# Zero columns between the heads of a pair in v, in a perceiver layer on 8 cores

### What does this kernel compute?

```python
q = (x @ wq.T).reshape(B, L, NH, HD)
k = (memory_tokens @ wk.T).reshape(B, M, NH, HD)
v = (memory_tokens @ wv.T).reshape(B, M, NH, HD)
attn = jnp.einsum('blhd,bmhd->bhlm', q, k) * scale
attn = jnp.where(memory_mask[:, None, None, :], attn, -jnp.inf)
attn = jax.nn.softmax(attn, axis=-1)
out = jnp.einsum('bhlm,bmhd->blhd', attn, v).reshape(B, L, C)
out = out @ wo.T
gate = jax.nn.sigmoid(x @ wg.T)
return gate * out
```

### What was edited?

v is held with 16 zero columns between the two heads of each pair: [head, zeros, head]. A product takes 32 of these 48 columns as weights, the first head with the zeros behind it or the zeros with the second head behind them, and only the 32 columns of that head's attention weights. The four products of a pair (two halves of the context rows, two heads) add up in the same 32 PSUM columns. A PV step has 32 products of 32 columns in place of 16 of 64. ScalarE's copy of v writes into the wider layout, GpSimd zeroes the middle columns once, and B_comb has one addition per part in place of two masked ones; the masks go from the table.

```diff
@@ -252,7 +250,7 @@
         cx = sb("cx", [P, B, 2, LM])
         cT = [sb("cTh", [P, 2, CT_RING, LM], F32R), sb("cTl", [P, 2, CT_RING, LM], F32R)]
         kk = sb("kk", [P, 2, B, LKP])
-        vv = sb("vv", [P, V_RING, 2, D])
+        vv = sb("vv", [P, V_RING, 2 * NH // HP, 3, HD])
         vend = sb("vend", [P, 2, B])
         mask8 = sb("mask8", [P, B, LK], U8)
         mbias = sb("mbias", [P, B, LK], BF16)
...
@@ -452,6 +450,7 @@
             g_.memset(mean16[:, :], 1.0 / D).then_inc(W_mean, 1)
             g_.memset(bits[:, :], ROOT_BITS).then_inc(W_one, 1)
             g_.memset(xf[:, D:D + 1], AM_FLOOR).then_inc(W_one, 1)
+            g_.memset(vv[:, :, :, 1, :].rearrange("p v n e -> p (v n) e"), 0.0).then_inc(W_one, 1)
             pool.wait_ge(W_set, 1)
 
             def root(n, ready, count, src, v, r, mul, add, s_v, s_r):
...
@@ -608,7 +607,8 @@
                     act.wait_ge(A_vp, g + 1)
                     if g >= V_RING:
                         act.wait_ge(A_pv, g - V_RING + 1)
-                    copy(vv[:, g % V_RING, :, :], xb(f"V{g}")[:, :].rearrange("p (c e) -> p c e", c=2)).then_inc(A_v, 1)
+                    copy(vv[:, g % V_RING, :, 0:3:2, :], xb(f"V{g}")[:, :].rearrange("p (n h e) -> p n h e", h=HP, e=HD)
+                         ).then_inc(A_v, 1)
                 elif k == "EXP":
                     g, r = step[1], step[2]
                     act.wait_ge(A_ttr, 4 * g + r + 1)
...
@@ -849,13 +849,9 @@
                     dve.wait_ge(B_e1, 2 * n)
                     if t:
                         dve.wait_ge(B_wp, t)
-                    ops = (xb(f"PV{t * BT + BT - 1}") if part else o_ps)[:, 0:2 * (b1 - b0) * 64].rearrange("p (b c) -> p b c", c=64)
+                    ops = (xb(f"PV{t * BT + BT - 1}") if part else o_ps)[:, 0:2 * (b1 - b0) * S].rearrange("p (b q) -> p b q", q=S)
                     mine = oT[t][:, b0:b1, :, :].rearrange("p b m q -> p (b m) q")
-                    v.scalar_tensor_tensor(out=mine, in0=ops[:, :, 0:S], scalar=tab[:, C_EVEN:C_EVEN + 1], in1=mine,
-                                           op0=ALU.mult, op1=ALU.add).then_inc(B_oe, 1)
-                    dve.wait_ge(B_oe, 2 * t + part + 1)
-                    v.scalar_tensor_tensor(out=mine, in0=ops[:, :, S:2 * S], scalar=tab[:, C_ODD:C_ODD + 1], in1=mine,
-                                           op0=ALU.mult, op1=ALU.add).then_inc(B_oT, 1)
+                    v.tensor_tensor(mine, ops, mine, ALU.add).then_inc(B_oT, 1)
                     dve.wait_ge(B_oT, 2 * t + part + 1)
                     for m in range(2):
                         v.tensor_tensor(oTs[t][:, m, b0:b1, :], oT[t][:, b0:b1, m, :],
...
@@ -1240,13 +1236,18 @@
                     to, slot = (xb(use), 0) if b == BT - 1 else (o_ps, b)
                     if b == BT - 1:
                         free(step)
+                    if g == 0:
+                        pe.wait_ge(W_one, 4)
                     for m in range(2):
+                        at = (2 * slot + m) * S
                         for c in range(2):
-                            for r in range(NR):
-                                at = (2 * slot + m) * 64
-                                pair = NR * m + r
-                                last = mm(to[RG * r:RG * (r + 1), at:at + 64], vv[:, g % V_RING, c, RG * pair:RG * (pair + 1)],
-                                          pt[:, g % 2, c, r * P + m * 64:r * P + (m + 1) * 64], start=(c == 0), stop=(c == 1))
+                            for h in range(HP):
+                                for r in range(NR):
+                                    pair = c * NH // HP + NR * m + r
+                                    q0 = r * P + m * 64 + h * S
+                                    last = mm(to[RG * r:RG * (r + 1), at:at + S],
+                                              vv[:, g % V_RING, pair, h:h + 2, :].rearrange("p h e -> p (h e)"),
+                                              pt[:, g % 2, c, q0:q0 + S], start=(c == h == 0), stop=(c == h == 1))
                     last.then_inc(A_pv, 1)
                 elif k == "B_rx":
 
```

More of the change, by code:

```diff
@@ L80 @@
 H_N = H_GAIN + NH
-C_EVEN = 0
-C_ODD = C_EVEN + 1
-C_CAUS = C_ODD + 1
+C_CAUS = 0
 C_M4 = C_CAUS + S
@@ L337, in perceiver @@
             sig(f"Q_{n}") for n in ("mv", "v", "r", "hn", "hTp", "hT", "qp", "qh", "bd"))
-        (B_rx, B_e1, B_oe, B_oT, B_oTs, B_wp, B_x1, B_mv, B_v, B_r, B_xTp, B_xTs) = (
-            sig(f"B_{n}") for n in ("rx", "e1", "oe", "oT", "oTs", "wp", "x1", "mv", "v", "r", "xTp", "xTs"))
+        (B_rx, B_e1, B_oT, B_oTs, B_wp, B_x1, B_mv, B_v, B_r, B_xTp, B_xTs) = (
+            sig(f"B_{n}") for n in ("rx", "e1", "oT", "oTs", "wp", "x1", "mv", "v", "r", "xTp", "xTs"))
         (B_qp, B_qs, B_sq, B_ss, B_nr, B_yg, B_srg, B_ra, B_rc, B_rr, B_vrp, B_vb) = (
@@ L1426, in shape_table @@
     t[p, C_ROW + p % S] = 1
-    t[:, C_EVEN] = (p // HD) % 2 == 0
-    t[:, C_ODD] = (p // HD) % 2 == 1
     t[:, C_CAUS:C_CAUS + S] = np.where(np.arange(S)[None, :] <= (p % S)[:, None], 0.0, -NEG)
```

### What does the profiler show before the change?

How to read it: one execution, slowest core, us unless ns; L and a number is a source line. 1 busy time by engine, 2 the same in 40 slices (tenths; PEclk the granted TensorE clock), 3 DMA queues, 4 the chain that set the end, 5 groups by cost and what they waited for, 6 DMA issues and landing times.

```text
span 98.5 us, 2858 instructions; the slowest of 8 cores (96.8 to 98.5 us)
## 1 busy us (share of the span) xinstructions
PE 93.2 (95%) x1047; PEld 73.7 (75%) x1047; DVE 76.2 (77%) x249; ACT 68.4 (69%) x176; POOL 39.8 (40%) x74
## 2 busy tenths in 40 slices
PE   5998999979999999999998999998997999879997
PEld 4686978877968867956987799775576777749866
DVE  0056559499999988589987898797999999867951
ACT  3417678599999999979996999780457342465160
POOL 4005389417999992620074424130694000330000
DMA  2999999998400000000000000000000000000011
GB/s 35 194 266 306 284 318 283 329 343 297 178 16 3 0 0 7 0 0 7 0 3 0 0 7 0 7 3 0 7 0 3 0 0 0 7 0 0 0 52 55
DMA packets 3997, 7.41 MB, mean 75 GB/s; under 512 B 400, under 2 KB 1808, under 8 KB 3984
## 3 DMA queue, kind: packets, MB, share of 16 engines
q1 hardware_dynamic: 3696, 6.71, 21.8%
q10 hardware_dynamic: 288, 0.52, 2.4%
HBM read 6.97 MB, written 0.26 MB: 73 GB/s over the span
## 4 chain that ended last, share of the span: by engine, by line
PE 51%; DVE 15%; DMA 12%; issue 9%; SPq 6%; ACT 4%; POOL 3%; DVEq 0%; POOLq 0%
DMA traw<-in_L_attn_w_proj 12%; PE x_ps L1107 11%; PE x_ps L1230 7%; PE o_ps L1408 6%; SPq L373 6%; PE o_ps L1248 3%; PE x_ps L1339 3%; PE x_ps L1222 3%; PE x_ps L1326 2%; PE x_ps L1354 2%; PE x_ps L1268 2%; POOL mbias L473 2%; PE x_ps L1208 2%; PE x_ps L1417 2%; PE x_ps L1388 1%
## 5 line engine op out<-in xcount | busy, mean ns | idle before, releaser
L1408 PE MATMUL o_ps<-blank 128*128 128x256 bf16 x128 | 16.9, 273 | 0.0
L615 ACT ACTIVATE pr<-pr,nb 128x257 f32<-128x257 f32 x32 | 16.3, 517 | 0.4 <-DVE nb L812 0.3
L812 DVE CUSTOM_DVE_ANT_0 pr<-x_ps,mbias 128x257 f32<-128x257 f32 x32 | 12.3, 416 | 2.2 <-PE x_ps L1222 1.5
L1408 PEld LDWEIGHTS o_ps<-blank 128*128 128x128 bf16 x128 | 12.2, 98 | 2.0 <-issue 0.2
L1230 PE MATMUL x_ps<-head,pr 128*128 128x128 f32 x64 | 9.1, 278 | 0.5 <-ACT pr L615 0.5
L419 POOL TENSOR_TENSOR cTl<-cx,cTh 128x512 fp32r<-128x512 f32 x6 | 8.3, 1382 | 2.9 <-ACT cTh L540 2.9
L1230 PEld LDWEIGHTS x_ps<-head,pr 128*128 128x128 f32 x64 | 7.0, 141 | 2.3 <-ACT pr L615 1.6
L540 ACT ACTIVATE pt<-x_ps 128x512 f32<-128x512 f32 x12 | 7.2, 606 | 0.1
L1107 PE MATMUL x_ps<-wvTh,cTh 128*128 128x256 f32 x32 | 7.1, 302 | 0.0
L515 POOL TENSOR_TENSOR spread<-rst,tab 128x128 f32<-128x128 f32 x8 | 5.5, 690 | 3.8 <-DVE rst L834 3.7
L540 ACT ACTIVATE cTh<-cx 128x512 fp32r<-128x512 f32 x8 | 5.1, 642 | 2.5 <-DMA cx<-in_ctx 2.5
(11 more groups left out here) (209 smaller groups left out, 238.2 us busy)
## 6 DMA issues: line engine op xcount, KB each, us to landing
cx<-in_ctx SPq DMA_DIRECT2D x7, 256.0 KB, 13.0
fraw<-in_L_ffn_w SPq DMA_DIRECT2D x2, 704.0 KB, 11.3
fraw<-in_L_ffn_w SPq DMA_DIRECT2D x1, 768.0 KB, 12.9
traw<-in_L_attn_w_qkv SPq DMA_DIRECT2D x1, 384.0 KB, 8.2
mask<-in_mask_BxS_bk SPq DMA_DIRECT2D x1, 257.0 KB, 8.4
fraw<-in_L_xattn_wk ACTq DMA_DIRECT2D x1, 256.0 KB, 3.6
cx<-in_ctx ACTq DMA_DIRECT2D x1, 256.0 KB, 5.9
xq<-in_x SPq DMA_DIRECT2D x2, 128.0 KB, 6.5
```

What stands on the lines that cost most here:

```text
L615: sc.activation(pr[:, g % P_RING, r, :], pr[:, g % P_RING, r, :], ACT.Exp, bias=nb[:, g, r:r + 1], scale=-1.0, accum_out=st[:, g, r:r + 1] ...
L812: v.tensor_tensor_reduce(out=pr[:, g % P_RING, r, :], in0=xb(f"S{g}", r)[:, 0:LK], in1=mbias[:, g, :], scale=1.0, scalar=0.1 * NEG, op0=AL ...
L1408: mm(o_ps[:, 0:D], blank[:, 0:P], blank[:, :], start=True, stop=True)
```

### How fast was the old version?

| what | value |
|---|---|
| time, median of 3 runs (lowest to highest) | 100.37 us (100.26 to 100.48) |
| time of the profiled execution | 100.52 us |
| its span on the slowest core (core 7) | 98.5 us |
| spans of the 8 cores | 96.8 to 98.5 us |
| TensorE matmul busy | 93.2 us (95%) |
| TensorE weight load busy | 73.7 us (75%) |
| VectorE busy | 76.2 us (77%) |
| ScalarE busy | 68.4 us (69%) |
| GpSimd busy | 39.8 us (40%) |
| chain of waits, TensorE's share | 51% |
| chain of waits, VectorE's share | 15% |

### What did the forecast say?

The prediction took TensorE to bound the kernel where the change acts: 100.37 us, plus 2.0 for the eight PV steps, minus 0.2 for VectorE's masked pairs, gives 102.2 us; range 100.1 to 104.3.

### Faster or slower?

Run time went up by 3.4%.

| | before | after |
|---|---|---|
| time, median of 4 runs (lowest to highest) | 100.31 us (100.23 to 100.48) | 103.68 us (103.0 to 104.51) |
| ratio, 95% interval | | 1.0337 (1.0244 to 1.0431) |
| time of the profiled execution, span of its slowest core | 100.52 us, 98.5 us | 103.0 us, 100.9 us |
| TensorE records: products, weight loads | 1047, 1047 | 1303, 1303 |
| first PV record to the core's last instruction, median of 8 cores | 72.56 us | 75.23 us |

The change made the kernel 3.4% slower. The last three rows are differences of start times of the trace, taken on each core; the part ahead of the first PV step hangs on when the inputs land and is left out of them.

What follows compares the result with a forecast made beforehand.

Steps and rivals of the forecast that it cites:

- TensorE bounds these stretches and passes added time on: All eight PV steps stand on the chain of waits, TensorE's work on both sides; added time passes on almost whole.
- the term for the PV steps: Eight products of attention weights with v: 16 records per column group take 0.70 us for 0.45, adding 2.0 us in eight.
- 44 ns for a short record in one column group: In the PV steps, short records don't shrink with their columns; at 44 ns each, 0.25 us more a step.
- a step with weights of the same shape and 68 columns: Products of the second block, 128x32 weights, done group after group: 1.40 us for 32 records, 44 ns each.
- rows whose weights or column numbers were not those of these steps: Profile rows: 128x32 weights with 68 columns, 44 ns a record; 128x128 weights with 8 columns, 111 ns.
- 0.2 us off for the masked pairs: On VectorE each of four masked pairs becomes one add; only the last, near the chain's end, counts, saving 0.2 us.
- Zeroing on GpSimd: Zeroing the middle columns of v comes early in the kernel and costs nothing.

### Why the prediction came near for another reason

The measured time, 103.68 us, lies in the range, 1.5 us above the forecast. That TensorE bounds these stretches and passes added time on, held. The step that failed is the term for the PV steps, the products of the attention weights with v.

- **What shorter records cost.** The forecast took 44 ns for a short record in one column group, from a step with weights of the same shape and 68 columns, and so 0.25 us more a step, 2.0 us in the eight steps. That was mis-sized: a step went from 0.58 to 0.69 us, 0.11 more, 0.9 in eight. Two steps in a row went from 1.03 to 1.29 us, so 64 more records take 0.60 us, 9.4 ns each or 38 ns in one column group, where a record of 64 columns took 14. Records do shrink with their columns here, though not by half. The forecast held that they do not, from rows whose weights or column numbers were not those of these steps.
- **What was not in the sum: the supply of instructions.** The main cause of the slower time is that TensorE ran out of instructions: a standstill on every core, 1.3 to 1.6 us idle and 1.5 to 1.8 us from the start of one record to that of the next, is 1.75 us of the 2.67 that the stretch from the first PV step to the end grew by. Twice the products are twice the instructions, 512 more in all. Where two PV steps follow each other TensorE now has 256 to issue, which take 1.29 us where nothing holds them up, and it stood still in the middle of them. With 66 instructions added at the very start the standstill moved by 33 records, which are 66 instructions, and new ones appeared in two other steps (105.32 us); with a step of twelve records of 256 columns (the values of another sequence) put between the two PV steps it was gone on every core and the kernel took 101.81 us, 1.7% over before in place of 3.4%; with 198 instructions added at the start it was gone on the four cores at a granted clock of 1.0, and there the stretch from the first PV step to the end fell from 75.23 to 73.48 us. So of 2.67 us added to that stretch 1.75 are the standstill and 0.9 the records. The transfers fit: a 16 KB block of TensorE's program was moved at 57.1 us and TensorE went on at 59.55, and over the 40 standstills of three traces (the changed kernel, the one with 66 instructions added, and the kernel before with each of its products cut in two) it went on 2.3 to 2.9 us after the start of the last such transfer. The Trainium skill (Runtime: NRT & Kernel Launch, Instruction fetch mechanics) says that instructions come in blocks of 16 KiB, 256 instructions, fetched while the present one is executed, with a cost that is "mostly hidden". The 16 KB transfers of this trace, one for every 240 to 269 TensorE instructions, agree with the block, and the 1.3 to 1.6 us are a case where the cost isn't hidden.
- **VectorE.** The forecast took 0.2 us off for the masked pairs. From the output projection of the second tile (B_wo) to the VectorE operation that reads it the time did fall, from 1.17 to 1.06 us, but the stretch from there to TensorE's last product of the feed-forward block grew from 27.73 to 27.87 us, so nothing stayed. With the masks kept and the records doubled alone, the kernel took 103.43 us, ratio 1.035 against 1.034, as slow as the whole change.
- **Zeroing on GpSimd** was to cost nothing. It took 0.74 us at 1.5 us, and no wait for it shows.

The forecast's 2.0 us for the steps stands against 0.9 + 1.75: two errors of opposite sign, and the cause that weighs more was missed. The rows that could have shown it were there: instruction transfers on the page, and two PV steps in a row on the chain. That the time came near the forecast is luck.

Three things stay open. The traced execution took 103.0 us, 2.5 over the traced one of before, while the median is 3.4 over; two of the four runs took 104.2 and 104.5 us and were not traced. Why a block is usable only some 2.5 us after its transfer was not tried; no run changed the transfer itself. And the kernel with 198 instructions added took 110.41 us, with two to four cores of each run at a granted clock of 0.84; so more instructions ahead helped a stretch on the other cores, and no run shows them helping the whole kernel.

### What carries over to other kernels?

Cutting a product in two with the sum of columns kept isn't free: count instructions as well as columns. Where many short instructions stand in a row, ask whether their blocks can come in time; a gap put down to "issue" in the middle of a step, after the same record on every core, was the sign here, and adding instructions far ahead of it was the test, since the gap then moved by just as many. Long products between the short ones hid the transfer here, and any other edit that adds instructions ahead may bring the gap to another place.

### What did the runs show of the hardware?

- TensorE can run dry of instructions: 16 KB moved at 57.1 us, next instruction at 59.55 us, and in between 1.31 us of standstill; with the masks kept and the records doubled the standstill at the same place was 1.31 to 1.86 us. In 40 standstills of three traces it went on 2.3 to 2.9 us after the start of the transfer.
- The standstills lie 512 instructions apart or at the same number (1211, 1723, 2235, counted from TensorE's first instruction), in three kernels; the ends of the 256-instruction blocks between them have none: in the kernel with 66 instructions added, the first instruction behind such an end came over 4.4 us after the transfer.
- A record of 128x32 weights with 32 fp32 columns, spread over four column groups, costs 9.4 ns at a granted clock of 1.0; one of 64 columns 14 ns.
- A kernel can get faster in a stretch by having more instructions ahead of it: 75.23 to 73.48 us with 198 more, on the four cores whose granted clock stayed at 1.0.
